# P x V with high and low probabilities in one moving operand of 448 columns, one PSUM bank per head

**Profiler page.** The page is one execution under the profiler, slowest core; times in us unless marked ns, Lnnn a source line. Parts: engine busy times, 40 slices in busy tenths (PEclk is TensorE's granted clock), DMA queues, the critical chain, the costliest instruction groups (busy, mean ns, idle before and its releaser), DMA issues. The chain is left out here.

```text
span 1756.7 us, 29937 instructions
## 1 busy us (share of the span) xinstructions
PE 1647.9 (94%) x11237; PEld 1463.8 (83%) x11238; DVE 1059.6 (60%) x2366; ACT 869.7 (50%) x1885; POOL 461.9 (26%) x714
## 2 busy tenths in 40 slices
PE   6899999999999999999999999796759999999997
PEld 3899999999999999999999999575648778888885
DVE  6677777777777777777777767663734434234321
ACT  5465566566566566566566566443323423233321
POOL 4122222222222222222222222336621222222111
PEclk9899999999999999999999999899869999999999
DMA  7010010010010010010010001376235554253422
GB/s 248 1 47 9 7 46 9 7 46 10 7 46 9 7 46 10 7 46 9 7 46 10 7 17 58 113 228 127 74 126 145 146 142 127 58 144 90 95 40 38
DMA packets 68540, 107.73 MB, mean 61 GB/s; under 512 B 18673, under 2 KB 41201, under 8 KB 68385
## 3 DMA queue, kind: packets, MB, share of 16 engines
q1 hardware_dynamic: 50496, 59.96, 12.4%
q0 software_dynamic: 9376, 17.41, 5.7%
q10 hardware_dynamic: 8544, 28.71, 4.6%
HBM read 82.55 MB, written 23.50 MB: 60 GB/s over the span
## 5 line engine op out<-in xcount | busy, mean ns | idle before, releaser
L1761 PE MATMUL ps_h<-w,x_rowsT 128*128 128x512 f32 x1152 | 279.6, 400 | 2.5 <-DVE x_rowsT L1708 1.4
L1297 DVE TENSOR_TENSOR pT_l<-ps_ring,pT_h 125x448 fp32r<-125x448 f32 x384 | 237.8, 620 | 63.4 <-ACT pT_h L1183 62.7
L1761 PEld LDWEIGHTS ps_h<-w,x_rowsT 128*128 128x128 f32 x1152 | 215.5, 189 | 53.9 <-DVE x_rowsT L1708 1.8
L1132 POOL TENSOR_TENSOR prob<-ipa_exp,rsum 112x8 f32<-112x8 f32 x128 | 25.8, 202 | 799.6 <-DVE rsum L1330 799.6
L1441 PE MATMUL ps_ring<-ident,prob 112*125 112x112 f32 x1536 | 228.7, 272 | 1.2 <-DVE pT_l L1297 1.0
L1136 POOL TENSOR_SCALAR prob<-prob,rsum 112x746 f32<-112x746 f32 x256 | 227.4, 901 | 0.0
L1215 ACT ACTIVATE prob<-ps_s,nmax 112x746 f32<-112x746 f32 x256 | 226.0, 885 | 0.0
L1441 PEld LDWEIGHTS ps_ring<-ident,prob 112*125 112x125 f32 x1536 | 208.0, 189 | 5.0 <-DVE pT_l L1297 1.8
L1183 ACT CAST pT_h<-ps_ring 125x448 fp32r<-125x448 f32 x384 | 206.9, 539 | 9.3 <-PE ps_ring L1441 0.8
L1419 PE MATMUL ps_ring<-ctxT_h,weights 128*128 128x376 f32 x768 | 206.2, 350 | 1.4 <-DVE ctxT_l L1279 1.4
L1459 PE MATMUL ps_ring<-pT_h,V 125*128 125x224 f32 x768 | 181.1, 281 | 17.6 <-DVE pT_l L1297 16.5
(11 more groups left out here) (214 smaller groups left out, 3107.8 us busy)
## 6 DMA issues: line engine op xcount, KB each, us to landing
stage<-in_L_ffn_c_fc ACTq DMA_DIRECT2D x6, 2304.0 KB, 8.5
stage<-in_L_ffn_c_proj ACTq DMA_DIRECT2D x6, 1536.0 KB, 9.7
oT_scratch<-oT SPq DMA_DIRECT2D x64, 112.0 KB, 2.3
weights<-oT_scratch SPq DMA_DIRECT2D x8, 896.0 KB, 8.3
stage<-in_L_ffn_c_fc SPq DMA_DIRECT2D x2, 3072.0 KB, 13.6
ctx_flat<-in_ctx SPq DMA_DIRECT2D x16, 375.0 KB
stage<-in_L_ffn_c_fc ACTq DMA_DIRECT2D x6, 768.0 KB, 5.5
x_flat<-in_x SPq DMA_DIRECT2D x8, 448.0 KB, 12.9
```

The lines of the kernel that those rows point to most:

```text
L1297: last = nc.vector.tensor_tensor(pT[1][at], ps[0:KC, 0:4 * TQ].rearrange("p (c n) -> p c n", c=4), pT[0][at].bitcast(F32), ALU.subtract)
L1761: mm = nc.tensor.matmul(ps_h[:, j], xT[:, a, c], W1[buf][:, m, c, j * 512:(j + 1) * 512], start=(n == 0), stop=(n == 3 * XC - 1))
```

**Starting point.**

| what | value |
| --- | --- |
| time, median of 3 runs (lowest to highest) | 1760.69 us (1760.47 to 1760.91) |
| profiled execution: its time, its span | 1758.52 us, 1756.7 us |
| PE busy, of the span | 1647.9 us, 94% |
| DVE busy | 1059.6 us, 60% |
| ACT busy | 869.7 us, 50% |
| P x V matmuls (L1459), with P_high and with P_low | x768 of 281 ns and x768 of 278 ns |
| PE idle just before the P_high ones | 17.6 us, 16.5 us of it ended by `pT_l` on VectorE (L1297) |
| 150 to 650 us of the span, all of it attention: PE, DVE, ACT busy | 491.08, 363.20, 301.44 of 500 us |

**Task.**

```python
B, N, CTX, HEADS, DIM_HEAD, IPA_TOKENS = 8, 224, 750, 16, 64, 4

def _attention(q_in, k_in, v_in):
    q = _split_heads(q_in)
    k = _split_heads(k_in)
    v = _split_heads(v_in)
    s = jnp.einsum('bhid,bhjd->bhij', q, k) * SCALE
    p = jax.nn.softmax(s, axis=-1)
    o = jnp.einsum('bhij,bhjd->bhid', p, v)
    return _merge_heads(o)
...
out = _attention(q_in, k_in, v_in)
out_ipa = _attention(q_in, ipa_k, ipa_v)
out = out + IPA_SCALE * out_ipa
return out @ Wo + bo + _lora(out, o_down, o_up, o_alpha)
```

**Patch.** P_high and P_low of a turned probability block now stand in one tensor `pT`, and one matmul moves both, in 448 columns, past the same weights. A bank thus holds one head: P_high in columns 0 to 223, P_low in 224 to 447. A pair has two `o` items instead of one, of 6 matmuls each instead of one of 24, placed one after the other. For each of them ScalarE copies 64 x 448 to `low_o`, VectorE adds the two halves of the partitions (64 x 448) into `halves`, and, after a wait on its own semaphore, the two halves of the columns (64 x 224) into `oT`.

```diff
--- before.py
+++ after.py
@@ -53,7 +53,7 @@
 E, F = 8, 768
 FC = F // P
 AHEAD = 6 + 2 + 5 + 6
-ITEMS = 8 + 3 * PAIRS + KCN * VG + 3 * UNITS + PAIRS
+ITEMS = 8 + 3 * PAIRS + KCN * VG + 3 * UNITS + 2 * PAIRS
 RING = 4
 STEP = P
 TOKENS = B * N
@@ -341,7 +341,7 @@
     query = lambda s: [("q", s)]
     v0 = [("v", 0, c) for c in range(KCN)]
     turn = lambda u, j: [("t", u, j)]
-    out = lambda s: [("o", s)]
+    out = lambda s: [("o", s, a) for a in range(2)]
     prologue = ctx + v0[:1] + key(0, 0) + key(0, 1) + xs + query(0) + v0[1:] + key(1, 0) + key(1, 1)
 
     def slots(last):
@@ -976,7 +976,7 @@
         Q = sb("Q", [P, 2, 2, N], F32R)
         V = sb("V", [KC, 2, KCN, VH, 2 * DH], F32R)
         prob = sb("prob", [TQ, 2, 2, 2, KHP])
-        pT = [sb(f"pT_{p}", [KC, 2 * KCN, N], F32R) for p in "hl"]
+        pT = sb("pT", [KC, 2, 2 * KCN, N], F32R)
         nmax = sb("nmax", [TQ, 2, 2, 2])
         ishift = sb("ipa_shifted", [TQ, 2, 2, 2, 2])
         iexp = sb("ipa_exp", [TQ, 2, 2, 2, 2])
@@ -985,7 +985,8 @@
         alpha = sb("o_alpha_sb", [P, 2])
         wo_raw = sb("wo_raw", [P, OC, D])
         up3 = wv_l[0:3 * RANK, 0, 0:D]
-        low_o = sb("low_o", [DH, 2, N])
+        low_o = sb("low_o", [DH, 2, 2 * N])
+        halves = sb("halves", [DH, 2, 2 * N])
         oT = sb("oT", [DH, 2, 2, N])
         ps_s = psum("ps_s", [TQ, 2, 2, 512])
         banks = psum("ps_ring", [P, RING, 512])
@@ -998,6 +999,7 @@
         item_ready = sem("item_ready")
         item_high = sem("item_high")
         item_done = sem("item_done")
+        halves_ready = sem("halves_ready")
         kipa_ready = sem("kipa_ready")
         scores_ready = sem("scores_ready")
         imax_ready = sem("imax_ready")
@@ -1069,7 +1071,7 @@
 
             def store(b, s, last):
 
-                sp.wait_ge(item_done, item_no(b, place[last]["o", s]) + 1)
+                sp.wait_ge(item_done, item_no(b, place[last]["o", s, 1]) + 1)
                 dst = dram["oT"][s * P:(s + 1) * P].rearrange("(h d) b n -> d h b n", d=DH)
                 sp.dma_start(dst[:, :, b, :], oT[:, s % 2]).then_inc(out_stored[s % 2], 16)
 
@@ -1180,13 +1182,13 @@
                     elif w[0] == "t":
                         u, j = w[1:]
                         q = u % 2
-                        last = nc.scalar.copy(pT[0][:, 4 * j:4 * j + 4, q * TQ:(q + 1) * TQ], ps[0:KC, 0:4 * TQ].rearrange("p (c n) -> p c n", c=4))
+                        last = nc.scalar.copy(pT[:, 0, 4 * j:4 * j + 4, q * TQ:(q + 1) * TQ], ps[0:KC, 0:4 * TQ].rearrange("p (c n) -> p c n", c=4))
                     elif w[0] == "d":
                         last = nc.scalar.copy(view["downT"][:, 4 * w[1]:4 * w[1] + 2], ps[0:3 * RANK, 0:2 * P].rearrange("r (c p) -> r c p", p=P))
                     elif w[0] == "w":
                         last = nc.scalar.copy(view["seen"][:, w[1]:w[1] + 1], ps[:, 0:1])
                     else:
-                        last = nc.scalar.copy(low_o[:].rearrange("p a n -> p (a n)"), ps[DH:P, 0:2 * N])
+                        last = nc.scalar.copy(low_o[:, w[2]], ps[DH:P, 0:2 * N])
                     last.then_inc(item_high, 1)
 
             def lora_highs():
@@ -1293,9 +1295,9 @@
                                                        V[:, g % 2, c, :, 0:DH].bitcast(F32), ALU.subtract)
                     elif w[0] == "t":
                         u, j = w[1:]
-                        at = (slice(None), slice(4 * j, 4 * j + 4), slice(u % 2 * TQ, (u % 2 + 1) * TQ))
-                        last = nc.vector.tensor_tensor(pT[1][at], ps[0:KC, 0:4 * TQ].rearrange("p (c n) -> p c n", c=4),
-                                                       pT[0][at].bitcast(F32), ALU.subtract)
+                        at = (slice(4 * j, 4 * j + 4), slice(u % 2 * TQ, (u % 2 + 1) * TQ))
+                        last = nc.vector.tensor_tensor(pT[:, 1][:, at[0], at[1]], ps[0:KC, 0:4 * TQ].rearrange("p (c n) -> p c n", c=4),
+                                                       pT[:, 0][:, at[0], at[1]].bitcast(F32), ALU.subtract)
                     elif w[0] == "d":
                         last = nc.vector.tensor_copy(view["downT"][:, 4 * w[1] + 2:4 * w[1] + 4], ps[0:3 * RANK, 2 * P:4 * P].rearrange("r (c p) -> r c p", p=P))
                     elif w[0] == "w":
@@ -1305,10 +1307,12 @@
                         last = nc.vector.scalar_tensor_tensor(out=wo_raw[:, c], in0=ps, scalar=alpha[:, 1:2], in1=wo_raw[:, c],
                                                               op0=ALU.mult, op1=ALU.add)
                     else:
-                        s = w[1]
-                        dve.wait_ge(out_stored[s % 2], b * (16 * PAIRS // 2) + 16 * (s // 2 + 1))
-                        last = nc.vector.tensor_tensor(oT[:, s % 2].rearrange("p a n -> p (a n)"), ps[0:DH, 0:2 * N],
-                                                       low_o[:].rearrange("p a n -> p (a n)"), ALU.add)
+                        s, a = w[1:]
+                        nc.vector.tensor_tensor(halves[:, a], ps[0:DH, 0:2 * N], low_o[:, a], ALU.add).then_inc(halves_ready, 1)
+                        if a == 0:
+                            dve.wait_ge(out_stored[s % 2], b * (16 * PAIRS // 2) + 16 * (s // 2 + 1))
+                        dve.wait_ge(halves_ready, 2 * (b * PAIRS + s) + (a + 1))
+                        last = nc.vector.tensor_tensor(oT[:, s % 2, a], halves[:, a, 0:N], halves[:, a, N:2 * N], ALU.add)
                     last.then_inc(item_done, 1)
 
             def maxima(b, u):
@@ -1450,14 +1454,14 @@
                             pe.wait_ge(item_done, item_no(b, place[True]["d", 1]) + 1)
                         mm = nc.tensor.matmul(ps, view["downT"][:, w[1]], up3, start=True, stop=True)
                     else:
-                        s = w[1]
-                        pe.wait_ge(item_done, number - n + (place[b == B - 1]["t", 2 * s + 1, 2] + 1))
-                        if s % 2 == 0:
+                        s, a = w[1:]
+                        if a == 0:
+                            pe.wait_ge(item_done, number - n + (place[b == B - 1]["t", 2 * s + 1, 2] + 1))
+                        if s % 2 == 0 and a == 0:
                             pe.wait_ge(vipa_loaded, 16 * (b * VG + (s // 2 + 1)))
-                        for a in range(2):
-                            for i, (c, m) in enumerate((c, m) for c in range(KCN) for m in range(2)):
-                                mm = nc.tensor.matmul(ps[:, a * N:(a + 1) * N], V[:, s // 2 % 2, c, s % 2 * 2 + a, :], pT[m][:, a * KCN + c, :],
-                                                      start=(i == 0), stop=(i == 2 * KCN - 1))
+                        for c in range(KCN):
+                            mm = nc.tensor.matmul(ps[:, 0:2 * N].rearrange("p (m n) -> p m n", m=2), V[:, s // 2 % 2, c, s % 2 * 2 + a, :],
+                                                  pT[:, :, a * KCN + c, :], start=(c == 0), stop=(c == KCN - 1))
                     mm.then_inc(item_ready, 1)
 
             def score(b, u, queries):
```

**Effect.** Slower: a run takes 3.1% more time than it did.

The kernel after took 1814.12 us (median of 4 runs, 1807.14 to 1815.66) against 1760.58 us for the kernel before: a ratio of 1.0308, 95% interval 1.0284 to 1.0332. It is slower, as forecast, but by 53.5 us where 32 were forecast, and just outside the range. The profiled execution of after took 1807.14 us, with a span of 1805.4 us.

What follows compares the result with a forecast made beforehand. The prediction took TensorE to bound the attention stage. To 1760.7 us it added 32 us, from 34 us lost in 56 slots and 2 us gained in the batches' last pairs: 1793 us, range 1768 to 1812.

Steps and rivals of the forecast that it cites:

- TensorE gains a little from 448 columns: In the attention stage's P x V, wider matmuls alone would gain TensorE some 0.25 us a pair, 16 us over 64 pairs.
- The ring of four holds up v: In the ring of four banks, v waits until VectorE finishes both heads at 536.25, beginning near 536.3 instead of 535.70.
- The loss of a slot: TensorE loses 0.6 us before v in seven of eight pairs a batch: 56 x 0.6 = 34 us.
- The rest of the pair has slack: Behind v in the pair, nothing is added, not even for the t item that waits for the first t.
- The last pairs of a batch: The eight last pairs of the batches gain about 0.2 us each, 2 us.

**Why the direction was right and the size too small.**

**What made the kernel slower.** VectorE's second, dependent adds, 128 of 0.38 us, standing in its queue at the point where TensorE is about to need banks. With them left out, and V x P_low with them, the kernel took 1758.35 us, beside 1757.81 us for the kernel before (ratio 1.0006), so that they carry practically the whole loss of 3.1%. With them moved to a place in the next slot where VectorE had been waiting for ScalarE, same instructions and same amount of work, it took 1764.64 us (1.0049). So most of the loss, five sixths or more, is their place and not their time.

**TensorE gains a little from 448 columns: right.** The forecast gave some 0.25 us a pair. The 12 matmuls take 2.55 us where 24 took 2.75, and the slot at each batch's end, where nothing waits for VectorE, went from 12.76 to 12.56 us: 0.20 us a pair, 13 us if it all counted. The wait swallows it in seven pairs of eight, as forecast. It would not have come out without the second adds either. From the first scores to the last, the kernel without them took 1041.2 us, and one with two items a pair and the old matmuls 1038.6.

**The ring of four holds up v: right as to the place, for the reason given.** The forecast said that v, four places behind the second o item, must wait until VectorE has finished both heads. In the slot of the third unit, v started 6.29 us after the scores before the change and 7.08 after it, right behind the end of VectorE's last add at 7.02. That the start of VectorE's chain is set by the end of ScalarE's exponentials was right too: with the first head's copy put between the two exponentials the kernel took 1795.30 us (1.0222) and not 1814. It is not the number of banks taken: with two items a pair, each in a bank of its own, but the old matmuls and one add of 224 columns a head, the kernel took 1754.37 us (0.9981).

**The loss of a slot was mis-sized: 0.6 us forecast, 0.8 measured.** This is the first term that failed. The forecast gave each head 0.61 us and an estimated 0.35 us, 0.96 in all, and let v begin the moment both were done. Measured in the slot of the ninth unit are 0.62 us for the first add, a gap of 0.1 us before the add that depends on it (555.34 + 0.62 to 556.05), and 0.38 us for that; the second head's adds began 1.02 us after the first head's. TensorE's matmul started 0.06 us behind the last add. Two heads and the start made 557.45 - 555.34 = 2.11 us where the sum had 1.92 and nothing for the start. Over 56 slots the 0.2 us are 11 of the 21 us by which the forecast missed. The Trainium skill's page "VectorE: DVE Perf Modes", in its section on the TRN2 errata, has (N + 151) / 0.96 ns for an fp32 `tensor_tensor` add, exact at 512 and 2048 columns. It gives an estimate of 391 ns for 224 columns and 624 for 448, and the trace, with 382 for the second adds and a mean of 613 for the first, agrees within 3%.

**"The rest of the pair has slack": wrong in the slots with norm steps, and thin in the others.** It is the second step that failed: the forecast put nothing for what VectorE's lateness does behind v. In the slot of the third unit that held, since v came 0.79 us late and the slot grew 0.81. But there is little room. Counting an item done with its first add gave v its bank 0.42 us sooner, and that slot grew only 0.27 us shorter, because the next t then waited for the low part of the first t, behind the same four adds. In the slot of the ninth unit the next scores waited for Q's low part, which stands behind them too and behind a norm step, and nothing was gained. The kernel took 1805.58 us (1.0268), some 8.5 us less than with the change as it was.

In the slots from the sixth unit on, where VectorE also has steps that normalise the next batch's input, the lateness reaches into the next slot. Before the change (timelines of PE and DVE) the maxima began 1.37 us after the scores:

```profile
521.25 1.28 PE L1475 MATMUL ps_s<-K,Q 64*112 64x376 f32 x12
...
522.62 0.15 DVE L1317 TENSOR_REDUCE nmax<-ps_s 112x2 f32<-112x8 f32 x1
```

after it, 2.04 us in the same place:

```profile
541.64 1.28 PE L1479 MATMUL ps_s<-K,Q 64*112 64x376 f32 x12
...
543.68 0.16 DVE L1321 TENSOR_REDUCE nmax<-ps_s 112x2 f32<-112x8 f32 x1
```

ScalarE's exponentials and VectorE's last low part of that slot follow the maxima, and so P x V began 1.04 us late for lack of it instead of 0.35. The slot of the ninth unit grew by 1.44 us in the batches with such steps, and by 0.76 us in the last batch, which has none. Which part of this is VectorE's time and which its meeting with GpSimd (below) was not separated. Even with the second adds left out this slot was 0.55 us longer than before the change (8.72 against 8.17), where one without norm steps was 0.11 us shorter. With two items a pair, the same places of the norm steps and the old matmuls it was 8.16, so here the wider copies and first adds are enough.

**The last pairs of a batch: half right.** They gained the 0.20 us each, but VectorE ended their adds so late that the next slot grew from 5.34 to 5.62 us; without the second adds it was 5.35. And the slot of the fifteenth unit lost 1.14 us. TensorE had started P x V there 1.22 us after the scores, against 1.40 in the third unit's slot, while VectorE's adds began later, at 5.13 us and not 4.97. The end of that chain is set by the exponentials, not by TensorE, so a slot in which TensorE came earlier lost more.

**A fall of the clock, not in the forecast.** In the last batch's slot of the thirteenth unit TensorE waited 1.83 us for a second add. Its granted clock then fell from 1.00 to 0.50, 1.2 GHz, for some 3 us, and a group of four matmuls took 1.09 us that had taken 0.64 before the change. That slot grew by 2.50 us; how much of it the clock cost was not separated.

Together, between the first and the last scores: 55 slots at 0.8 us make 44 us. The slots of the ninth and the fifteenth unit add some 7, those of the tenth 1.4, the first of each batch 2, and the long one in the last batch 1.7. Off go 1.4 us for the last pairs and some 2.4 in the slots of the eleventh unit, whose norm step, slow before, came earlier. That makes the 52 us that the scores' starts show, and nearly all of the 53.5 us in the measured times.

**What to carry to other kernels.**

A matmul that does two jobs in one and leaves the sum to VectorE trades cheap accumulation in PSUM for serial work on the engine that frees the banks. Here TensorE gained 0.20 us a pair, and the slots with a P x V grew by 0.8 us all the same. An engine that is 60% busy can still end a wait in every pair: what counts is what stands ahead of the release in its queue, and what starts its chain. Count all later items of the same queue as well, and an operation that needs nothing from the bank any more goes behind the release, to where the engine was idle. A kernel with the new list of items and the old arithmetic is worth its run: here it was 2.9 us shorter between the scores than the kernel before, all of it from norm steps that the longer list had moved, and it was also shorter than the new matmuls without their second adds.

**What the runs showed of the hardware.**

TensorE's granted clock fell from 1.00 to 0.50, 1.2 GHz, right behind a wait of 1.83 us in the kernel after. In the same place of the kernel before the wait was 0.71 us and the clock stayed at 1.00.

A VectorE operation on two columns takes 0.14 us alone and up to 0.81 us while GpSimd works. Timeline of POOL and of DVE in the kernel after:

```profile
548.89 1.77 POOL L1138 TENSOR_SCALAR prob<-prob,rsum 112x746 f32<-112x746 f32 x2
```

```profile
548.98 0.81 DVE L943 TENSOR_TENSOR root<-root 112x2 f32<-112x2 f32 x1
...
550.25 0.42 DVE L946 SCALAR_TENSOR_TENSOR root<-root 112x2 f32<-112x2 f32 x1
...
551.04 0.14 DVE L949 SCALAR_TENSOR_TENSOR root<-root 112x2 f32<-112x2 f32 x1
...
551.64 0.14 DVE L943 TENSOR_TENSOR root<-root 112x2 f32<-112x2 f32 x1
```

The second of them ends at 550.67, with GpSimd's pair of instructions (548.89 + 1.77 = 550.66); the first ends at 549.79, about halfway through the pair. The ones after it are short. The low parts beside them, which read one operand from PSUM, show no such delay. Steps with one input, in SBUF, are slowed too: in the kernel before, one of 112 x 2 (L936) took 0.16 us alone and 0.74 beside GpSimd, and one of 112 x 512 (L1268) 0.53 and 1.08. The statistics of 112 x 512 (L1258) took 0.68 us with it and without. What tells these apart was not tested. The Trainium skill, "GPSIMD Engine Reference", section 1 (Specifications), says that GpSimd's SBUF interfaces are shared with VectorE and that instructions with two SBUF inputs contend; for the steps in these rows the trace agrees. The change's second adds have two SBUF inputs as well, but never met GpSimd: all 128 took 0.382 to 0.385 us.
